# Products without use in two TensorE waits, and another split of the last tile's columns

## The diff under test

Nine products of 128 x 512 whose result nobody reads are put ahead of the first FFN transposes, with the claim of bank 6 (`take`) moved ahead of them. Five more go ahead of tile 6's down product. The pieces of tile 7 become 512 and 192 columns. With that, ScalarE's rounding of tile 7 waits for both pieces of the product `h`, and VectorE's for both of ScalarE's.

```diff
-WARM_UP, KEEP_WARM = 20, {"mod": 2, "xT": 3}
+WARM_UP, KEEP_WARM, SEAM_WARM, TAIL_WARM = 20, {"mod": 2, "xT": 3}, 9, 5
...
         def pieces(T):
 
-            return ((0, FA * P), (FA * P, FF)) if T in (0, OWN - 1) else ((0, FF),)
+            at = {0: FA * P, OWN - 1: (FA + 1) * P}.get(T)
+            return ((0, at), (at, FF)) if at else ((0, FF),)
...
                         act.wait_ge(F["hv"], made(T - 1, n))
+                        if T == OWN:
+                            act.wait_ge(F["h"], made(T - 1))
                         nc.scalar.activation(ha_ps[(T - 1) % 2][:, lo:hi], hv[:, (T - 1) % 2, lo:hi], ACT.Abs,
...
                     turn_x(T + 1)
+                if T == OWN:
+                    keep_busy(0, TAIL_WARM)
                 if there(-2):
...
                     if T == 1:
+                        take(6, None)
+                        keep_busy(6, SEAM_WARM)
                         pe.wait_ge(F["pad"], 1)
                     pe.wait_ge(F["hq"], made(T - 1, 0))
                     after(pe, F["hqTLb"], T - 1)
-                    if T == 1:
-                        take(6, None)
                     for f in range(FA):
...
+            def keep_busy(bank, n):
+                for _ in range(n):
+                    nc.tensor.matmul(banks[:, bank, :], guH[:, 0, 0:P], guH[:, 0, 0:512], start=True, stop=True)
...
-                        dve.wait_ge(F["ha"], made(T - 1, n))
+                        dve.wait_ge(F["ha"], made(T - 1, n) if T < OWN else made(T - 1))
```

## The program it belongs to

```python
def fp4_quant_dequant(x):
    xb = x.reshape(shape[:-1] + (shape[-1] // BLOCK, BLOCK))
    scale = jnp.max(jnp.abs(xb), axis=-1, keepdims=True) / 6.0
    scale = jnp.maximum(scale, jnp.float32(1e-12))
    xn = xb / scale
    idx = jnp.searchsorted(_MID, jnp.abs(xn))
    q = _GRID[idx] * jnp.sign(xn) * scale
    return q.reshape(shape)

def fp4_linear(x, w):
    return jnp.einsum('bsk,nk->bsn', fp4_quant_dequant(x), fp4_quant_dequant(w))

h = _layernorm(x) * (1 + ca) + sa
x = x + ga * attention(h)            # cumulative k v^T, 16 heads of 16
h = _layernorm(x) * (1 + cb) + sb
gate = fp4_linear(h, w_gate)         # 256 -> 704
y = fp4_linear(h, w_up)              # 256 -> 704
x = x + gb * fp4_linear(_silu(gate) * y, w_down)   # 704 -> 256
```

## The kernel as it stood

| what | value |
|---|---|
| time, median of 3 executions | 185.23 us (185.18 to 185.64) |
| the profiled execution's own time | 186.21 us |
| its span, slowest core (core 0) | 184.5 us |
| spans of the eight cores | 182.1 to 184.5 us |
| mean granted TensorE clock of core 0 | 0.980 |
| busy: TensorE, VectorE, ScalarE, GpSimd | 90%, 75%, 55%, 60% of the span |
| TensorE idle at the seam, core 0 | 3.16 us, ended at 125.60 us |
| TensorE idle ahead of tile 6's down product, core 0 | 1.56 us, ended at 173.54 us |

### One profiled run, no edit

How to read it: one execution, slowest core, us unless ns; L and a number is a source line. 1 busy time by engine, 2 the same in 40 slices (tenths; PEclk the granted TensorE clock), 3 DMA queues, 4 the chain that set the end, 5 groups by cost and what they waited for, 6 DMA issues and landing times.

```text
span 184.5 us, 3428 instructions; the slowest of 8 cores (182.1 to 184.5 us)
## 1 busy us (share of the span) xinstructions
PE 166.5 (90%) x1173; PEld 127.5 (69%) x1173; DVE 139.2 (75%) x351; ACT 101.2 (55%) x208; POOL 110.3 (60%) x161
## 2 busy tenths in 40 slices
PE   7889979579999999999999979957999999999684
PEld 7783635334677854678777768845988888889563
DVE  1917899793496892585968998599999998786940
ACT  3225979969748967482957545352443533343310
POOL 5502466399048998024592998789788775344430
PEclk9999999999999999999999999996999999999889
DMA  5899991000000000000000000000000000100000
GB/s 130 202 293 264 326 298 44 2 0 0 0 2 4 0 4 0 0 4 2 0 5 0 4 0 0 0 4 0 2 28 5 28 28 0 32 0 28 28 28 28
DMA packets 6692, 8.41 MB, mean 46 GB/s; under 512 B 530, under 2 KB 5522, under 8 KB 6676
## 3 DMA queue, kind: packets, MB, share of 16 engines
q1 hardware_dynamic: 6528, 8.19, 14.8%
q10 hardware_dynamic: 148, 0.01, 0.1%
HBM read 7.16 MB, written 1.05 MB: 44 GB/s over the span
## 4 chain that ended last, share of the span: by engine, by line
PE 55%; DVE 25%; issue 6%; DMA 4%; POOL 4%; ACT 3%; SPq 0%; POOLq 0%; DVEq 0%
PE banks L1054 8%; PE banks L888 8%; PE banks L1072 6%; DMA wmod_sb<-wmod 4%; PE banks L915 4%; PE banks L897 4%; PE banks L979 4%; PE banks L935 3%; PE banks L967 3%; DVE f_hmax L1376 2%; DVE f_h L1369 2%; PE banks L850 2%; PE banks L948 2%; PE banks L944 2%; DVE f_hs L1352 2%
## 5 line engine op out<-in xcount | busy, mean ns | idle before, releaser
L1054 PE MATMUL banks<-guH,f_xqTH 128*128 128x512 f32 (+1 forms) x48 | 19.3, 402 | 0.0
L1054 PE MATMUL banks<-guL,f_xqTH 128*128 128x512 f32 (+1 forms) x48 | 18.5, 386 | 0.0
L1054 PE MATMUL banks<-guH,f_xqTL 128*128 128x512 f32 (+1 forms) x48 | 18.4, 382 | 0.0
L1072 PE MATMUL banks<-wdH,hqTH 128*128 128x256 f32 (+1 forms) x48 | 15.7, 326 | 2.4 <-DVE hqTL L1322 2.4
L850 PE MATMUL banks<-wqkv,hT 128*128 128x512 f32 x32 | 15.6, 609 | 0.8 <-ACT hT L613 0.7
L888 PE MATMUL banks<-hT,wqkv 128*128 128x512 f32 x32 | 14.9, 602 | 1.3 <-ACT cb_row L566 0.9
L474 POOL TENSOR_TENSOR f_ha<-f_ha,f_hnsc 128x704 f32<-128x704 f32 (+2 forms) x10 | 11.4, 1148 | 7.3 <-DVE f_ha L1359 7.0
L487 POOL TENSOR_TENSOR f_hv<-f_h,f_hr 128x704 f32<-128x704 f32 (+2 forms) x10 | 11.5, 1153 | 6.1 <-DVE f_hr L1382 6.1
L1239 DVE SCALAR_TENSOR_TENSOR phiT<-banks,bqk,ex 128x512 f32<-128x512 f32 x8 | 6.0, 751 | 11.8 <-ACT ex L648 11.8
L445 POOL TENSOR_SCALAR_AFFINE_SELECT sT<-sT 128x1024 f32<-128x1024 f32 x8 | 8.7, 1092 | 9.2 <-ACT sT L685 9.2
L1072 PE MATMUL banks<-wdL,hqTH 128*128 128x256 f32 (+1 forms) x48 | 14.2, 295 | 0.0
(11 more groups left out here) (180 smaller groups left out, 508.2 us busy)
## 6 DMA issues: line engine op xcount, KB each, us to landing
X<-x_own SPq DMA_DIRECT2D x2, 512.0 KB, 13.1
wmod_sb<-wmod SPq DMA_DIRECT2D x1, 1024.0 KB, 12.8
out<-X SPq DMA_DIRECT2D x8, 128.0 KB, 1.8
raw_d<-w_down SPq DMA_DIRECT2D x1, 704.0 KB, 10.3
raw_gu<-w_gate SPq DMA_DIRECT2D x1, 640.0 KB, 10.7
raw_gu<-w_up SPq DMA_DIRECT2D x1, 640.0 KB, 10.8
phiT<-x_first SPq DMA_DIRECT2D x2, 256.0 KB, 3.1
wmod_sb<-wmod SPq DMA_DIRECT2D x1, 512.0 KB, 8.0
```

The lines of the kernel that those rows point to most:

```text
L1054: last = nc.tensor.matmul(banks[:, 3 * p + piece, 0:w], x[:, p, kc, :], g[:, kc, lo:lo + w], start=(n == 0), stop=(n == len(products) - 1))
L1072: last = nc.tensor.matmul(y_ps, a[0:rows, p, f, :], w[0:rows, f, :], start=(n == 0), stop=(n == len(products) - 1))
```

## Measured

Slower: a run takes 0.69% more time than it did.

| | median us | executions | ratio to the kernel before, 95% interval |
|---|---|---|---|
| before | 185.38 (184.97 to 186.69) | 20 | |
| after | 186.76 (185.42 to 189.41) | 20 | 1.0069 (1.0044 to 1.0094) |

A forecast was written before the change was run, and what follows sets the result against it. VectorE was taken to bound to about 147 us, TensorE from 149.6 to 168.9, then VectorE, GpSimd and TensorE alternating. Seam 0 and tail near zero, leaning 0.1 us faster, gave 185.1 us, range 184.3 to 185.8.

The forecast's parts named there:

- The seam: Nine products in the 3.16 us wait before the first FFN transposes delay nothing, should hold the clock; gain put at 0.
- The longer first piece: Tile 7's tail: GpSimd's 512-column first piece takes 1.06 us, not 0.84; core 4, its clock kept, ends 0.4 us later.
- Both pieces together cost GpSimd the same: Tail, tile 7: GpSimd's sum over both pieces is unchanged, so the second half isn't earlier; VectorE's new wait within 0.1 us.
- The gain of the falling cores: Tail: core 0 keeps its clock in tile 6's down product, gains about 1.05 us and ends near 183.5 us.
- The slowest core was at 184.5 us and is again: End of kernel: core 4 takes over from core 0 as slowest, near 184.5 us, so the sum is near zero.
- My slower side: Tail: late cores never lose the clock and only pay the longer first piece, 185.65 us; chance of slower 0.17.

## Afterwards

### Why the prediction was wrong

**The main cause.** The new split of the last tile made the kernel slower. With the split alone it took 187.18 us, 1.0092 times the kernel before (1.0056 to 1.0128). With both sets of products without use and the old split of 384 and 320 columns it took 0.9976 (0.9951 to 1.0002), and with everything 1.0069. The split acts in two ways: it makes the tail 0.84 us longer on every core, and it leaves waits of 0.39 and 0.70 us ahead of the last transposes and the last down product, behind which a core may lose the clock for that product, at 1.48 us. (With the old split the last six transposes and that product had waits of 0.36 and 0.27 us between them.) The two ways had about equal parts. After the change the 18 executions average 186.75 us, against 185.47 us before; the 10 without a core of 185 us or more average 186.08, so about 0.6 us are there without the fall, and the 8 with one (187.59) add the other 0.7.

**The seam: forecast at 0, right.** Nine products in the 3.16 us wait held the clock at 1.00 on all cores. From the first FFN transposes to the first of tile 6 it was 45.50 us before on core 0, where the clock fell, 45.51 us on core 4, where it held, and 45.48 us after the change. VectorE sets the pace there: it was busy for 5.79 of the 6.00 us from 125 to 131 us. The fall isn't free in all cases: on a core of the kernel with only the tail products, which was at half clock from about 123.3 to 129 us (0.66 mean over 121 to 131 us), the stretch took 46.11 us. The Trainium skill, page "TensorE: Matmul & The Clock Gate", section "What's actually happening", says that the clock is set by how busy the engine has been recently and is only released by activity; the traces agree, as the clock behind the seam went from 0.73 to 1.00 on core 3 with the nine products. Core 4 had kept 1.00 behind the same wait without them, so the wait does not lose it every time.

**The longer first piece: forecast at 0.4 us on a core with its clock held, about right.** Measured 0.48 us, from tile 6's down product to the last tile's first transposes (2.52 to 3.00 us). GpSimd's piece went from 0.84 to 1.06 us, as estimated from the columns, and the two VectorE steps ahead of it from 0.55 and 0.56 to 0.68 and 0.69 us. The three steps grew by 0.22, 0.13 and 0.13 us, 0.48 us in sum. TensorE, which before was still in its product when the piece was done, now waits 0.39 us for it.

**"Both pieces together cost GpSimd the same", and so nothing else in the tail moves: this step failed.** GpSimd's sum was the same (1.06 and 0.51 us in place of 0.84 and 0.73). But I had put the stretch ahead of tile 6's down product at nothing for it, and that stretch grew from 2.05 to 2.41 us. VectorE's small second scale step (`f_hsc`, 12 columns) took 0.53 us in place of 0.18. It began at 172.57 us, while GpSimd was in its 512-column scaling, and ended at 173.10, 0.03 us behind GpSimd's end at 173.07. With 448 columns the pair ended at 172.90 and 172.87 us, and the step took 0.29 us. With 384 columns the step began at 172.89, when GpSimd was just ending (172.90), and took 0.18 us. So in these three pairs the step doesn't end before GpSimd's does, and that delays everything behind it on VectorE, the part that tile 6's product waits for included. The trace of the kernel before already had such pairs, on its chain of waits. On its core 0:

```profile
120.16 0.84 POOL L487 TENSOR_TENSOR f_hv<-f_h,f_hr 128x384 f32<-128x384 f32 x1
...
120.71 0.33 DVE L1379 TENSOR_SCALAR f_hsc<-f_hmax 128x20 f32<-128x20 f32 x1
...
134.66 0.72 POOL L480 TENSOR_TENSOR f_xc<-f_xn,cb_row 128x256 f32<-128x256 f32 x1
...
134.91 0.52 DVE L1379 TENSOR_SCALAR f_hsc<-f_hmax 128x44 f32<-128x44 f32 x1
```

These steps end at 121.04 and 135.43 us, 0.04 and 0.05 us behind GpSimd's; the 44-column step takes 0.19 us where GpSimd is idle. The 0.36 us could have been read there. The Trainium skill, page "GPSIMD Engine Reference", lists in its specifications that GpSimd's SBUF interfaces are shared with VectorE, with contention for VectorE instructions in a 2-port mode or with two SBUF inputs; these pairs fit that, but no run here tells which mode the step used.

**The gain of the falling cores: the term was mis-sized.** I forecast 1.05 us for core 0. The fall itself is worth 4.01 - 2.52 = 1.49 us in tile 6's product, and the split takes back 0.84 us of it, which leaves 0.65. With the old split kept, both sets of products brought the median span over all cores from 182.9 to 182.0 us. The longest core, which sets the time, went only from 183.8 to 183.6 us. That fits what I had read from core 4, a core that was late and yet had kept the tail's clock: it has nothing to win there. The products alone bring about 0.2%, which isn't clear of noise (0.9951 to 1.0002).

**"The slowest core was at 184.5 us and is again": the starting point was too high.** The 184.5 us came from one profiled execution of 186.21 us, while the median then was 185.23. Over 43 executions of the kernel before, the longest core had a median of 183.8 us. After the change it was 184.6 us, next to my 184.5 for the late core. That is partly luck, as this figure lacked the 0.36 us. Set against a typical execution, my own figure would have meant about 0.7 us slower and not no change.

**Not foreseen: the fall in the last down product.** I let the clock hold from the tail products on. On core 3 of the profiled execution it fell at the start of the last product, which took 4.08 us instead of 2.60. Core 4 had the same waits 0.07 us later and kept its clock. In 8 of 18 executions (10 of 20 with the two left out) some core had at least two such losses (mean clock 0.982 or less) and set a time over 187 us; of these only the profiled one shows where they were, on core 3: one at the start of the program (0.91 in the first 20 us), and one in the last product. That the waits let it fall is shown by filling them: with one product in the first and two in the second no execution of 11 had a span of 185 us or more. My slower side, 185.65 us, had only the longer piece in it: it lacked the 0.36 us and this fall, and so the range ended at 185.8 us.

What stays open: with the last waits filled, the ratio is still 1.0047, and 1.0047 - 0.9976 is 1.3 us, while the traces show 0.84 us. About 0.4 us of it lies outside the spans: the time beyond the longest span was 2.2 us on average there and 1.8 us with the old split. Nor do the runs tell why a core loses the clock in one execution and keeps it in the next with the same waits.

### What to carry to other kernels

Keeping TensorE's clock up pays on the core that ends last and where TensorE ends the chain, not by the mean clock: here the median core gained 0.9 us and the time 0.2%, within the noise. Before a forecast starts from the span of one profiled execution, compare that execution's time with the median. Try such filling and a new split of the work as separate kernels, since here one covered the other. When the first piece of a split grows, look at what waits for that piece alone, and at the small steps of the other engine that will now run beside it; sums over both pieces hide both.

### What the runs showed of the hardware

- A small VectorE step (`f_hsc`, one input, 12 to 44 columns) takes 0.18 to 0.19 us alone. Begun while GpSimd was in a step with two input tensors, it ended 0.03 to 0.05 us behind GpSimd's step: it took 0.53 us beside 512 columns, 0.29 us beside 448, and 0.33 and 0.52 us in the two pairs of the kernel before. Not every small step is held: in the kernel before, one of 16 columns (L1344, at 122.41 us on core 0) took 0.16 us inside a GpSimd step of 16 columns that ran from 122.29 to 122.62 us.
- The granted clock fell from 1.00 to 0.50 in the last down product behind waits of 0.39 and 0.70 us with six transposes in between, on one core of eight in the profiled execution. The wait ahead of tile 6's product, unfilled, was 1.56 us in the kernel before, and three of eight cores lost the clock in that product; with the seam products alone it was the same 1.56 us, and all eight kept 1.00 there. With the split alone and 1.92 us unfilled, seven of eight lost it in that product, two of these stayed at half clock on into the last one, and the eighth in the last one alone.
- With only the seam products, 4 of 10 executions had a span of 185.0 us or more, against 4 of 43 of the kernel before. No trace shows where these cores lost the clock, so whether a fall that is avoided at one place comes at a later one is not shown.
